# A stack of four graph layers in one kernel: preparation in another order, and the first attention kernel built already transposed

**Profile.** How to read it: one execution, slowest core, us unless ns; L and a number is a source line. 1 busy time by engine, 2 the same in 40 slices (tenths; PEclk the granted TensorE clock), 3 DMA queues, 4 the chain that set the end, 5 groups by cost and what they waited for, 6 DMA issues and landing times.

```text
span 1926.3 us, 30834 instructions
## 1 busy us (share of the span) xinstructions
PE 1902.7 (99%) x11260; PEld 1660.1 (86%) x11260; DVE 1556.1 (81%) x4207; ACT 1285.5 (67%) x2588; POOL 137.3 (7%) x199
## 2 busy tenths in 40 slices
PE   7999999999999999999999999999999999999998
PEld 6888888888888888888888888888888888888886
DVE  5678888888888888878888888888878888888886
ACT  5566757576675866757576675866667576675754
POOL 0000010100001000010100001000000100001010
PEclk9999999999999999999999999999999999999999
DMA  4100010010101001010010101001010000101000
GB/s 153 55 12 12 1 45 1 12 34 12 34 1 45 1 12 34 1 45 1 12 34 12 34 1 44 1 12 34 1 45 1 25 21 12 34 1 45 1 12 34
DMA packets 23671, 44.45 MB, mean 23 GB/s; under 512 B 2656, under 2 KB 2912, under 8 KB 23520
## 3 DMA queue, kind: packets, MB, share of 16 engines
q1 hardware_dynamic: 22672, 42.21, 6.5%
q10 hardware_dynamic: 848, 0.26, 0.1%
HBM read 25.70 MB, written 16.78 MB: 22 GB/s over the span
## 4 chain that ended last, share of the span: by engine, by line
PE 97%; DVE 2%; ACT 1%; DMA 0%; issue 0%; ACTq 0%; POOLq 0%; POOL 0%; DVEq 0%
PE psum L501 20%; PE psum L534 18%; PE psum L347 10%; PE psum L355 8%; PE psum L573 6%; PE psum L566 6%; PE psum L567 6%; PE psum L458 6%; PE psum L351 5%; PE psum L462 3%; PE psum L549 3%; PE psum L615 2%; PE psum L616 2%; PE psum L622 2%; DVE zs L1112 1%; DMA full<-in_L_gnn_wk_dram 0%
## 5 line engine op out<-in xcount | busy, mean ns | idle before, releaser
L534 PE MATMUL psum<-zs,xs 128*128 128x512 f32 x1024 | 286.9, 392 | 0.5 <-DVE zs L1112 0.5
L762 ACT ACTIVATE zs<-psum 128x512 fp32r<-128x512 f32 (+1 forms) x456 | 234.9, 531 | 69.9 <-PE psum L355 47.0
L1112 DVE TENSOR_TENSOR zs<-psum,zs 128x512 fp32r<-128x512 f32 (+1 forms) x456 | 253.7, 608 | 15.4 <-ACT zs L762 15.3
L534 PEld LDWEIGHTS psum<-zs,xs 128*128 128x128 f32 x1024 | 192.1, 188 | 39.6 <-DVE zs L1112 0.9
L355 PE MATMUL psum<-ident,full 128*128 128x128 f32 x1348 | 194.1, 275 | 11.7 <-DMA full<-in_L_gnn_wk_dram 10.7
L355 PEld LDWEIGHTS psum<-ident,full 128*128 128x128 f32 x1348 | 154.7, 141 | 47.5 <-issue 10.7
L762 ACT ACTIVATE full<-psum 128x512 f32<-128x512 f32 (+1 forms) x320 | 141.4, 461 | 45.8 <-PE psum L534 45.8
L534 PE MATMUL psum<-zs,vs 128*128 128x512 f32 x512 | 158.0, 390 | 0.0
L762 ACT ACTIVATE full<-full,last_shift,last_rstd 128x512 f32<-128x512 f32 x63 | 48.0, 809 | 151.4 <-DVE last_shift L1224 148.8
L458 PE MATMUL psum<-vs,zs 128*128 128x512 f32 x512 | 140.2, 396 | 0.5 <-ACT vs L762 0.5
L347 PE MATMUL psum<-vs,zs 128*128 128x512 f32 x504 | 136.3, 392 | 0.0
(11 more groups left out here) (199 smaller groups left out, 4717.0 us busy)
## 6 DMA issues: line engine op xcount, KB each, us to landing
full<-in_x_dram SPq DMA_DIRECT2D x32, 512.0 KB, 4.7
out_dram<-full SPq DMA_DIRECT2D x31, 512.0 KB, 3.0
full<-in_L_gnn_W_grav_dram SPq DMA_DIRECT2D x2, 1024.0 KB, 7.7
full<-in_L_gnn_W_O_dram SPq DMA_DIRECT2D x2, 1024.0 KB, 5.3
full<-in_L_gnn_W_V_dram SPq DMA_DIRECT2D x2, 1024.0 KB, 5.3
full<-in_L_gnn_W_lang_dram SPq DMA_DIRECT2D x2, 512.0 KB, 5.3
full<-in_L_gnn_W_lang_dram SPq DMA_DIRECT2D x1, 1024.0 KB, 5.1
out_dram<-full SPq DMA_DIRECT2D x2, 256.0 KB, 2.0
```

Source lines behind the costliest of these rows:

```text
L534: last = mm(bank, x[s][:, e, cols], both_kinds(s, lo, e), start=(part == 0 and n == 0), stop=(part == 1 and n == 5))
L762: return nc.scalar.activation(dst, src, func, **kw)
L1112: return tt(dst, src, plain(hi), ALU.subtract)
```

**Timings so far.**

| what | value |
|---|---|
| time, median of 3 runs | 1930.89 us (1928.74 to 1931.56) |
| the profiled execution's own time | 1928.11 us |
| its span in the profile | 1926.3 us |
| TensorE matmul busy | 1902.7 us (99%) |
| VectorE busy | 1556.1 us (81%) |
| ScalarE busy | 1285.5 us (67%) |
| GpSimd busy | 137.3 us (7%) |
| granted TensorE clock, mean | 0.999 |
| chain that ended last | TensorE 97%, VectorE 2%, ScalarE 1% |

**Reference program.**

```python
x = _layernorm(x + _L0_gnn_ref(x, wq, wk, adj, bm))      # softmax attention over the features
x = _layernorm(x + _L1_gnn_ref(x, adj, W_lang, W_grav, W_V, W_O, ...))
x = _layernorm(x + _L2_gnn_ref(x, adj, adj, bias))        # x times (adj * adj), plus bias
x = _layernorm(x + _L3_gnn_ref(x, adj, W_lang, W_grav, W_V, W_O, ...))   # as _L1, own weights

def _L1_gnn_ref(h, causal_mask, ...):
    z_l, z_g, v = h @ W_lang.T, h @ W_grav.T, h @ W_V.T
    zn  = z_l / max(norm(z_l), EPS)
    A_l = max(zn @ zn.T, 0) * not_eye
    d2  = max(sq + sq.T - 2 * z_g @ z_g.T, 0)
    A_g = exp(-d2 / (2 * sigma * sigma)) * not_eye
    K_l = A_l * mask / rowsum(A_l * mask)                 # mask = adj
    K_g = A_g * mask / rowsum(A_g * mask)
    K   = w_l * K_l + (1 - w_l) * K_g
    return (K @ v) @ W_O.T
```

**Change tried.** Two parts act on the kernel at once.

The preparation: TensorE runs ten matmuls on the identity first, starts the first weight product before the adjacency matrix is transposed, and waits for the adjacency columns only ahead of `adj_x`. The second weight's load waits until the first weight is rounded, and the small loads come behind the third weight. `prepare_adj` (masks and the squared adjacency matrix) moves from the preparation into the first seam slot of VectorE. `w2_hi` gets its place in an unused corner of another weight's tile.

The middle slots: for l = 0, K was built by rows and then transposed on TensorE in four pieces. Now the masked cosines are made a second time with the transposed mask `adj_off_t` (the Gram matrix is symmetric), the row sums are taken from the rows as before, the per-row coefficient is spread and transposed on TensorE in two pieces (`coef_rows`), and VectorE scales and adds the transposed K directly (`kernel_turned`). `norm_rows`, `gauss` and `kernel_rows` for l = 0 move to the end of the slot before. For l = 1 nothing changes but the counting of semaphores.

```diff
         adj_rhs_lo = sbuf("adj_rhs_lo", [P, NT, nodes + 2], F32R)
         adj_off = sbuf("adj_off", [P, NT, nodes])
-        w2_hi = sbuf("w2_hi", [P, NT, nodes], F32R)
+        adj_off_t = sbuf("adj_off_t", [P, NT, nodes])
         w2_lo = sbuf("w2_lo", [P, NT, nodes], F32R)
         bm_col = sbuf("bm_col", [P, NT])
         bias2_row = sbuf("bias2_row", [P, U])
...
-        loads = [(w1l, nat_a, None, 0), (w1g, nat_b, None, 0), (w1o, nat_a, w_split, 2), (w1v, nat_b, w_split, 4),
+        loads = [(w1l, nat_a, None, 0), (w1g, nat_b, w_rounded, 2), (w1o, nat_a, w_split, 2), (w1v, nat_b, w_split, 4),
                  (w3l, nat_a, prep_pe, 8), (w3g, nat_b, w_split, 6), (w3o, nat_a, w_split, 8),
...
                 return mm(dst, src, ident[:], is_transpose=True, start=True, stop=True)
-            pe.wait_ge(ident_ready, 2)
-            pe.wait_ge(adj_loaded, 16 * 5)
-            for c in range(NT):
-                for o in range(NT):
-                    last = flip(psum[1][:, 3, c * nodes + o * P:c * nodes + (o + 1) * P],
-                                adj_nat[:, o, c * P:(c + 1) * P])
-            last.then_inc(adj_t_done, 1)
+            def warm_up():
...
+                pe.wait_ge(warm_ready, 1)
+                for n in range(WARM):
+                    mm(psum[0][:, n % 2, :], VS[0][:, 0, 0:P], VS[0][:, 0, :], start=True, stop=True)
+            def transpose_adj():
+                pe.wait_ge(ident_ready, 2)
+                pe.wait_ge(adj_loaded, 16)
+                for c in range(NT):
+                    for o in range(NT):
+                        last = flip(psum[0][:, 3, c * nodes + o * P:c * nodes + (o + 1) * P],
+                                    adj_nat[:, o, c * P:(c + 1) * P])
+                last.then_inc(adj_t_done, 1)
             def prepare_first():
                     if n == 1:
                         pe.wait_ge(w_split, 1)
                     for t in range(FT):
-                        if t == 3 and n == 0:
-                            pe.wait_ge(adj_prep, 1)
                         for e in (0, 1):
                             mm(psum[1][:, t, t * P:U], a[:, e, t * P:(t + 1) * P], c[:, e, t * P:U],
                                start=(n == 0 and e == 0), stop=False)
+                transpose_adj()
                 pe.wait_ge(w_split, 2)
                 for t in range(FT):
                     for n, (a, c) in enumerate(terms):
...
             def norm_rows(s, j, l, values_in_bank=True):
-                pe.wait_ge(mat_ready[s], j * 2 + (l + 1))
+                pe.wait_ge(mat_ready[s], j * 3 + (2 * l + 1))
                 if values_in_bank:
                     pe.wait_ge(vl_ready[s], j * 4 + (2 * l + 1))
                 for t in range(NT):
                     for n in range(NT):
                         last = flip(psum[s][:, 3, m * nodes + n * P:m * nodes + (n + 1) * P],
                                     halves(M[s][:, 0, :])[:, n, m * P:(m + 1) * P])
+                last.then_inc(kt_done[s], 1)
+            def coef_rows(s, j):
+                pe.wait_ge(mat_ready[s], j * 3 + 2)
+                for t in range(NT):
+                    last = flip(psum[s][:, 3, nodes + t * P:nodes + (t + 1) * P], squares(M[s][:, 0, :])[:, t, :])
                 last.then_inc(kt_done[s], 1)
             def mix_values(s, j, l, lo_next=None):
...
             def start():
+                warm_up()
                 prepare_first()
+                pe.wait_ge(adj_prep, 1)
                 adj_x(0, 0)
                 prepare(1)
                 prepare(2, (0,))
                 mirror(0)
+                k_rows(0, 0)
                 prepare(2, (1, 2, 3))
-                k_rows(0, 0)
                 prepare(3, (0,))
                 mirror(2)
                 prepare(3, (1, 2, 3))
...
                 transpose_x(0, 0, 0)
+                prepare(7, (3,))
             def middle_slot(s, js, l, r, jr):
-                norm_rows(r, jr, 0)
                 project_first(s, js, l)
                 project(s, js, l, 0, (2, 3))
-                project(s, js, l, 1, (0, 1))
-                transpose_k(r, jr, 0)
-                project(s, js, l, 1, (2, 3))
+                coef_rows(r, jr)
+                project(s, js, l, 1, (0, 1, 2, 3))
                 mix_values(r, jr, 0)
                 for part in range(2):
                     for m in range(NT):
                 values_tail(s, l, 0)
                 symmetrise(s, js, l)
                 values_head(s, l, 1)
+                if l == 0:
+                    norm_rows(s, js, 0)
                 transpose_x(r, jr, 1)
                 values_tail(s, l, 1)
...
                 symmetrise(s, js, l, (1,))
                 values_head(s, l, 1, ds=(3,))
                 transpose_x(r, jn, 0)
+                if l == 0:
+                    norm_rows(s, js, 0)
                 values_tail(s, l, 1)
...
                     run(m[:, n, :], m[:, n, :], scale=mix[l][:, 1:2]).then_inc(gmix_ready[s], 1)
             def split_kt(s, j, l):
-                act.wait_ge(kt_done[s], j * 2 + (l + 1))
-                run(ZS[s][:, 0, :], psum[s][:, 3, :]).then_inc(kth_ready[s], 1)
+                if l:
+                    act.wait_ge(kt_done[s], j * 2 + 2)
+                    run(ZS[s][:, 0, :], psum[s][:, 3, :]).then_inc(kth_ready[s], 1)
+                else:
+                    act.wait_ge(k_ready[s], j * 2 + 1)
+                    run(ZS[s][:, 0, :], M[s][:, 3, :]).then_inc(kth_ready[s], 1)
+            def spread_coef(s, j):
+                act.wait_ge(row_coef_ready[s], j + 1)
+                run(squares(M[s][:, 0, :])[:, 0:NT, :],
+                    row_coef[s][:].unsqueeze(2).to_broadcast([P, NT, P])).then_inc(mat_ready[s], 1)
             def split_x2(s, j):
                 act.wait_ge(rstd_ready[s], j * 3 + 2)
...
                 split_weight(0)
                 split_x(0, 0)
+                prepare(0)
                 split_weight(1)
-                prepare(0)
+                prepare(1)
                 split_adj_x(0, 0)
-                prepare(1)
                 mirror(0)
+                prepare(2, (0,))
                 split_weight(2)
-                prepare(2)
+                prepare(2, (1,))
                 softmax_columns(0, 0)
-                softmax_rows(0, 0)
+                softmax_row(0, 0, 0)
+                softmax_row(0, 0, 1)
+                prepare(2, (2, 3))
+                softmax_exp(0, 0, 0)
+                softmax_exp(0, 0, 1)
+                low_slope(0, 0, 0)
+                low_slope(0, 0, 1)
                 mirror(2)
-                attention_start(0, 0)
+                split_att(0, 0, 0)
+                split_att(0, 0, 1)
                 split_weight(3)
                 attention_end(0, 0)
                 prepare(3)
...
             def middle_slot(s, js, l, r, jr):
-                gauss(r, jr, 0)
-                mix_gauss(r, jr, 0)
                 split_z(s, js, l, 0, 0)
+                spread_coef(r, jr)
                 split_z(s, js, l, 0, 1)
                 split_kt(r, jr, 0)
                 split_z(s, js, l, 1, 0)
...
                 spread_l(s, js, l)
                 normalise(r, jr, 2)
                 split_xt(r, jr, 1)
+                if l == 0:
+                    gauss(s, js, 0)
                 split_v(s, js, l, 1)
             def seam_slot(s, js, l, r, jr, jn):
...
                 normalise(r, jn, 0)
                 spread_l(s, js, l)
                 split_xt(r, jn, 0)
+                if l == 0:
+                    gauss(s, js, 0)
                 split_v(s, js, l, 1)
             def last_slot(s, j, r):
...
-            dve.wait_ge(adj_t_done, 1)
-            link(nc.vector.tensor_copy(adj_rhs[:, :, 0:nodes],
-                                       psum[1][:, 3, :].rearrange("p (t m) -> p t m", m=nodes)))
-            link(nc.vector.tensor_copy(adj_rhs_hi[:], adj_rhs))
-            low(adj_rhs_lo[:], adj_rhs, adj_rhs_hi[:]).then_inc(adj_prep, 1)
+            nc.vector.tensor_copy(VS[0][:, 0, :].rearrange("p (t m) -> p t m", m=P),
+                                  ident[:].unsqueeze(1).to_broadcast([P, FT, P])).then_inc(warm_ready, 1)
+            def split_adj():
+                dve.wait_ge(cols_loaded, 16 * 4)
+                dve.wait_ge(adj_t_done, 1)
+                link(nc.vector.tensor_copy(adj_rhs[:, :, 0:nodes],
+                                           psum[0][:, 3, :].rearrange("p (t m) -> p t m", m=nodes)))
+                link(nc.vector.tensor_copy(adj_rhs_hi[:], adj_rhs))
+                low(adj_rhs_lo[:], adj_rhs, adj_rhs_hi[:]).then_inc(adj_prep, 1)
+                nc.vector.tensor_copy(adj_off_t[:], adj_rhs[:, :, 0:nodes])
             def prepare_adj():
...
             def cosine_start(s, j, l):
                 dve.wait_ge(sym_done[s], j * 2 + (l + 1))
-                stt(halves(M[s][:, 0, :]), psum[s][:, 0:NT, 0:nodes], 0.0, adj_off[:], ALU.max,
-                    ALU.mult).then_inc(masked_ready[s], 1)
```

(122 more changed lines are left out.)

1 line of the change is left out of this document (removed).

**Predicted.** The prediction took TensorE to bound the kernel, gapless in the middle slots, but made to wait there by VectorE's added work: 15 x 2.3 = 35, less 3 slack, less 6 at the start, 1930.9 + 32 - 6 = 1957 us, range 1936 to 1973.

**Outcome.** Change in run time: +1.4%.

The changed kernel takes 1958.01 us (median of 4 runs, 1957.55 to 1958.28) beside 1930.99 us for the kernel before in the same session: 1.0142 times as long, 95% interval 1.0124 to 1.0159. The forecast was 1957 us, range 1936 to 1973.

What follows compares the result with a forecast made beforehand.

Steps and rivals of the forecast that it cites:

- VectorE's chain ahead of layer 2 has nearly no slack: Middle slots: VectorE's chain releases ScalarE's last normalisation and rounding just before TensorE takes layer 2's input; nearly nothing is left.
- each turn loses 2.3 us, 1.4 in the slot behind a seam and 0.9 in the other: Two middle slots per turn: 15 turns with the last normalisation lose 15 x 2.3 = 35 us, before the small slack.
- VectorE gets about 1.4 us more to do: Middle slot: masking the Gaussian 0.68, scaling two halves 0.88 and adding 0.68 come; the 0.88 us mixing pair goes.
- The second masking: Middle slot: masking the cosines again falls into the 1.57 us in which VectorE waits for the transposes.
- 3 us of the loss would vanish in a small slack: Middle slots: of the 35 us lost over 15 turns, 3 us are taken off for the small slack.
- the preparation gives back 6 us: Start: weight products no longer behind adjacency columns; some 6 of 10.73 us back, less the later second weight and moved masks.
- the saved transposes only let TensorE wait longer at layer 2: Middle slots: two of four transposes per batch saved, at most 9.6 us over 32 batches, only make TensorE wait longer.
- the prediction's rival: Middle slots: VectorE's additions fit into waits, TensorE stays gapless and keeps both gains, 1930.9 - 7 - 6 = 1918 us; faster 0.15.
- The sum, +26 us: Whole kernel: 32 us lost in the middle slots less 6 us won at the start, 1930.9 + 32 - 6 = 1957 us.
- VectorE's added work is all that holds layer 2: Middle slots: what VectorE adds, about 1.4 us, TensorE waits at layer 2.

**Why the time came out near the forecast, though two of its terms were off.**

The main cause of the loss: building the layer-0 kernel turned makes VectorE's stretch between the row coefficient and the shift of the last normalisation 1.63 us longer (11.22 us instead of 9.59), and this stretch had no slack. It releases ScalarE's last normalisation, this one's end releases the rounding of layer 2's input, and TensorE, which had run into layer 2 without a gap, waits 0.9 us for it in 30 middle slots and starts its matmuls anew behind each wait. With the new preparation but the old middle slots the kernel took 1919.4 us; with the turned construction 1958.0. With a 0.60 us mask and one hidden wait taken out of the turned construction the stretch was 10.62 us, 0.59 us shorter per slot, and the kernel took 1939.5. The chain of waits of the changed kernel, from a row coefficient to layer 2 (start us, us, engine, what), runs over VectorE and ScalarE all the way, and TensorE appears only at its end:

```profile
346.14 0.16 DVE row_coef L1439
346.30 0.60 DVE full L1440
346.90 0.60 DVE vs L1162
347.50 0.80 DVE full L1447 x2
...
348.32 0.76 DVE full L1450
349.11 0.64 ACT zs L791
349.77 1.89 DVE zs L1162 x3
351.66 1.20 DVE last_stats L1270 x2
...
353.93 0.67 DVE full L1489
354.63 0.69 DVE stats L1245
...
357.28 1.52 ACT full L791 x2
358.81 0.62 ACT xs L791
...
359.47 0.51 PE psum L639
```

Point by point:

- **That VectorE's chain ahead of layer 2 has nearly no slack** was right. One VectorE operation, added to the old middle slots with a result nobody reads, made VectorE's stretch 0.57 us longer, and it cost 0.57 and 0.56 us in the two kinds of slot and 16.7 us in all.
- **That each turn loses 2.3 us, 1.4 in the slot behind a seam and 0.9 in the other**, was right within 0.2 us: 1.58 and 0.79, and 0.12 in a seam slot, 2.50 in all. In the second kind the row scaling indeed moved into idle time, so that the coefficient starts 2.10 us behind the slot's first projection (371.91 - 369.81) and not 2.90 (377.13 - 374.23), 0.80 us earlier where the prediction's 1.4 and 0.9 allow for 0.5. That the two add up to 2.37 us is in part luck: the first was put 0.18 us too low, the second 0.11 too high.
- **That VectorE gets about 1.4 us more to do** was near: the stretch grew by 1.63 us. The prediction took the recorded lengths of neighbouring rows, 512 wide at 0.68 us, but the next operation starts before the recorded end: 0.60 us behind the mask, 0.67 behind the adding. The scaling is 0.10 us dearer than the mixing pair that it replaces (0.90 and 0.80, start to start), and one small product for the row coefficient, 0.08 us, was not counted. That is 1.45 us. Most of the rest of the 1.63 stands at VectorE's split of the turned kernel, which follows ScalarE's rounding of it (349.11 and 349.77 in the chain above): four splits took 2.43 us from the first start to the next operation and now take 2.59. The second masking was put into an idle time of 1.57 us for both kinds of slot; the slot behind a seam had only 0.85, which was enough. The Trainium skill, "VectorE: DVE Perf Modes", The TRN2 errata, gives (N+151)/0.96 ns for an fp32 tensor_tensor add, 691 ns at 512; the recorded lengths here, 0.68 to 0.69 us for the splits, agree.
- **That 3 us of the loss would vanish in a small slack** was wrong. The operation added to the old slots came through whole in one kind of slot and to within 0.01 us in the other, so no slack of 0.1 us a slot was there. The middle slots' part of the change cost 38.6 us where 32 were forecast; these 3 us and the 2.50 us a turn in place of 2.3 are most of the difference.
- **That the preparation gives back 6 us** was the other mis-sized term: alone it gave 10.7 us by the medians and 8.7 us by the profiled spans (1917.6 instead of 1926.3). The 10.73 us at the start were read as the only idle time to win. By the timelines the first weight product starts 5.3 us earlier in the changed kernel (6.18 instead of 11.47), near the 6, but the first projection of the loop 9.7 us earlier (77.99 instead of 87.70): the rest was won behind the first wait. There TensorE had stood for remainders and rounded weights, 1.23 us the longest time, and its idle time up to that projection fell from 3.6 to 0.9 us. The 48 matmuls of the first weight product, idle time left out, also went from 9.3 to 7.8 us. In the changed kernel the ten matmuls on the identity come first and are the slow ones, 4.06 us for ten 512 wide, where 512-wide ones in the loop start every 0.23 us; that they are why the product is faster fits the rows but is not shown, as no run took them out. The first slot gives some of the gain back.
- **That the saved transposes only let TensorE wait longer at layer 2** was right. With ScalarE spreading numbers that were ready earlier in place of the coefficient, TensorE lost its 16 waits ahead of these transposes (7.6 us), layer 2's waits grew from 27.2 to 31.3 us, and the time fell by only 0.9 us. In turn 0, where no last normalisation is waited for, the saving does show: the second middle slot takes 24.78 us instead of 25.09. The 7 us that the prediction's rival keeps of the 9.6 are not worked out in it.
- The sum, +26 us, came out at +27, because two sizes were off and offset each other: the loss was put 6.6 us too low, the gain 4.7 us too low by the medians. The nearness is in part luck.
- **That VectorE's added work is all that holds layer 2** held for this change, but by 0.1 to 0.2 us in a slot, and that too was luck. The prediction left out that VectorE's scaling has to wait for the coefficient to go over ScalarE and TensorE. With the scaling taken from a mask that lies ready, and this wait cut, the kernel still took 1958.0 us, so in the changed kernel VectorE's own work ends last. With the 0.60 us mask alone left out it took 1954.1 us, 3.9 us less and not the 18 that 0.60 us in 30 slots come to, because the wait came out of hiding; with both out, 1939.5. So the omission cost the forecast of the whole nothing, but by the prediction's mechanism alone one would expect the whole 18 us back without the mask.

What stays open: the 0.12 us by which the second seam slot is longer, 1.8 us in 15 turns, was not followed further; no run took it apart. Nor did a run take apart the preparation.

**What to carry to other kernels.**

An engine that is busy 81% of the span can have no slack at all in one stage: ask, for the stage a change acts on, whether the waiting engine's next input comes just in time, and charge added work there in full. Work saved on a gapless engine is worth nothing if it lies ahead of a point where that engine then waits for another. Where taking one operation off the path gives back much less than its length, look at the trace of that run for the wait that came out of hiding, and take both away together before the theory is dropped.

**What the runs showed of the hardware that was not expected.**

A wait of TensorE cost more here than the profile lists for it. In the changed kernel's slot behind a seam, matmuls into layer 2 would have followed at 0.23 us each; the last two before it start at 357.93, so layer 2 was due at 358.39 and came at 359.47, 1.08 us late beside 0.93 listed. The first matmul behind the wait then took 0.51 us where the ones in the stream take 0.40, and the next started 0.34 us behind it instead of 0.23. Together this is 1.19 us, 0.26 more than the row says. The 0.15 us between 1.08 and 0.93 are the overlap of recorded matmuls: one lasts 0.39 us where the next starts 0.23 us behind it, and the row counts from the recorded end. Even without a listed wait the kernel before was not quite at the stream's pace there: its first matmul of layer 2 took 0.45 us and the next followed after 0.29, with the input ready only 0.1 us ahead. So the lengths of the slots, and not the sum of waits, give the loss.
